# Projections in 32-column pieces, and row-maximum products on 32x32 tiles, in a gated cross-attention kernel

## What was changed

In the steps of keys and values each product with 128 stationary columns becomes four with 32, written to the four 32-row parts of the bank, and the order of the three products of a pair becomes high by high, low by high, high by low (stationary by moving). Each product of a set becomes four of 32 rows and 32 columns, so 16 for a set. The first chunk's keys and the queries keep their products. Steps that change: 28; products with their weight loads: 336 become 1344, and 112 become 448.

```diff
@@ -607,7 +607,12 @@
                 if kind == "K" and at == 0 and k % HALF == 0:
 
                     pe.wait_ge(split_lo[f"c{c}"], k // HALF + 1)
-                last = pair_product(pe, bank, left, right, [k], start=(k == 0), stop=(k == KT - 1))
+                (w_high, w_low), (high, low) = left(k), right(k)
+                for i, (w, to) in enumerate(((w_high, high), (w_low, high), (w_high, low))):
+
+                    for col in range(0, P, W):
+                        last = pe.matmul(bank[col:col + W], w[:, col:col + W], to, start=(k == 0 and i == 0),
+                                         stop=(k == KT - 1 and i == 2))
                 if k == KT - 1:
                     last.then_inc(bank_filled, 1)
                 if k == 0 and n == TURN_STEP:
@@ -676,8 +681,10 @@
                 if i > 0 and h == HG - 1:
                     pe.wait_ge(set_free, HG * i)
                 rows = slice(h * W, (h + 1) * W)
-                last = pe.matmul(banks[:, RING + h, :], out_h[rows, hi_buffer("Q", 0), g, s * P:(s + 1) * P],
-                                 out_h[rows, hi_buffer("K", c), g, :], start=True, stop=True)
+                for at in range(0, P, W):
+                    last = pe.matmul(banks[at:at + W, RING + h, :],
+                                     out_h[rows, hi_buffer("Q", 0), g, s * P + at:s * P + at + W],
+                                     out_h[rows, hi_buffer("K", c), g, :], start=True, stop=True)
                 if h >= HG - 2:
                     last.then_inc(set_filled, 1)
 
```

## The program it belongs to

```python
# x [4,1024,512], ctx [4,2048,512], H = 16 heads of W = 32
x = x + tanh(g_xattn) * attention(layernorm(x), ctx, ctx, mask)
x = x + tanh(g_ffn) * ffn(layernorm(x))

# attention
q = heads(x_q @ Wq.T + bq); k = heads(x_k @ Wk.T + bk); v = heads(x_v @ Wv.T + bv)
scores = einsum('bhqw,bhkw->bhqk', q, k) / sqrt(W) - 10000.0 * (1.0 - mask)
h = einsum('bhqk,bhkw->bhqw', softmax(scores), v)

# ffn: a low-rank controller picks one of 64 units in each of 32 groups
quant_mask = argmax((xf @ m1) @ m2 + mb, axis=-1)
res = relu(xf . w1[picked]) . w2[picked] + b2
```

## Where the time went without the edit

| | |
|---|---|
| median of runs | 412.36 us |
| the profiled execution's own time | 411.5 us |
| its span, first to last instruction, slowest core | 409.7 us (cores: 404.5 to 409.7) |
| PE busy | 385.0 us (94%), 3327 products |
| DVE busy | 331.7 us (81%) |
| POOL busy | 247.8 us (60%) |
| ACT busy | 212.0 us (52%) |
| line 521, DVE, mask and maximum of a set's bank | x112, 718 ns mean, 73.8 us busy |
| line 679, PE, a set's product, 32x128 | x112, 384 ns mean, 14.7 us busy |

### Its profile

The page is one execution under the profiler, slowest core; times in us unless marked ns, Lnnn a source line. Parts: engine busy times, 40 slices in busy tenths (PEclk is TensorE's granted clock), DMA queues, the critical chain, the costliest instruction groups (busy, mean ns, idle before and its releaser), DMA issues.

```text
span 409.7 us, 8369 instructions; the slowest of 8 cores (404.5 to 409.7 us)
## 1 busy us (share of the span) xinstructions
PE 385.0 (94%) x3327; PEld 160.4 (39%) x3327; DVE 331.7 (81%) x652; ACT 212.0 (52%) x370; POOL 247.8 (60%) x125
## 2 busy tenths in 40 slices
PE   0979999999999999999999999999989997999996
PEld 0434343343333333333333333333364443545443
DVE  1754899899989999999999999667669999696751
ACT  3274254644446777777878777999931111111100
POOL 1062477999755999999999999999940100101010
PEclk9989999999999999999999999999999999999999
DMA  7999999999995730230006000360001141322230
GB/s 198 266 267 227 242 179 289 268 301 296 324 317 208 223 114 2 94 113 2 4 2 207 2 2 2 92 205 17 17 11 26 27 78 30 72 54 51 53 77 26
DMA packets 41271, 51.06 MB, mean 125 GB/s; under 512 B 20096, under 2 KB 29968, under 8 KB 40976
## 3 DMA queue, kind: packets, MB, share of 16 engines
q1 hardware_dynamic: 36624, 33.75, 31.4%
q0 software_dynamic: 4608, 16.78, 13.3%
HBM read 29.11 MB, written 9.44 MB: 94 GB/s over the span
## 4 chain that ended last, share of the span: by engine, by line
PE 59%; DVE 24%; POOL 6%; issue 5%; ACT 3%; DMA 2%; SPq 0%; POOLq 0%; ACTq 0%; DVEq 0%
PE banks L1004 11%; PE banks L145 11%; PE banks L147 10%; PE banks L146 10%; DVE maxima L940 9%; PE banks L1061 6%; PE banks L679 3%; DVE banks L958 3%; POOL arena L858 2%; PE banks L630 2%; PE banks L1067 2%; DVE arena L1397 2%; DMA arena<-in_ctxT 2%; POOL arena L863 2%; PE banks L648 2%
## 5 line engine op out<-in xcount | busy, mean ns | idle before, releaser
L907 ACT ACTIVATE arena<-banks 128x512 f32<-128x512 f32 x256 | 134.8, 618 | 30.9 <-PE banks L1004 29.3
L940 DVE TENSOR_REDUCE maxima<-banks 128x1 f32<-128x512 f32 x144 | 92.8, 685 | 9.1 <-PE banks L1004 9.1
L1004 PE MATMUL banks<-Q_stack,K_stack 98*32 98x512 f16 x1024 | 98.4, 381 | 0.6
L521 DVE CUSTOM_DVE_ANT_0 banks<-banks,arena 128x512 f32<-128x512 f32 x112 | 73.8, 718 | 5.9 <-PE banks L679 5.8
L1061 PE MATMUL banks<-arena,V 128*32 128x512 f32 x512 | 71.6, 594 | 0.7 <-ACT arena L893 0.7
L1004 PE MATMUL banks<-K_stack,Q_stack 97*32 97x512 f16 x576 | 65.4, 383 | 2.9 <-DVE maxima L940 2.2
L1230 POOL TENSOR_TENSOR V<-V,arena 128x512 f32<-128x512 f32 x4 | 5.1, 1267 | 92.4 <-PE banks L147 92.4
L958 DVE TENSOR_TENSOR banks<-banks,arena 128x512 f32<-128x512 f32 (+1 forms) x59 | 48.2, 818 | 10.0 <-ACT arena L907 9.8
L1004 PEld LDWEIGHTS banks<-Q_stack,K_stack 98*32 98x32 f16 x1024 | 31.6, 95 | 57.2 <-ACT arena L907 37.3
L858 POOL TENSOR_TENSOR arena<-arena 128x1536 f32<-128x1536 f32 (+1 forms) x16 | 51.2, 3199 | 3.6 <-ACT arena L907 3.4
L863 POOL TENSOR_TENSOR arena<-arena 128x1536 f32<-128x1536 f32 (+1 forms) x16 | 51.2, 3200 | 2.3
(11 more groups left out here) (141 smaller groups left out, 533.3 us busy)
## 6 DMA issues: line engine op xcount, KB each, us to landing
arena<-in_w POOLq DMA_DIRECT2D x16, 512.0 KB, 10.4
w_spilled<-arena POOLq DMA_DIRECT2D x16, 512.0 KB, 8.3
K_stack<-w_spilled SPq DMA_DIRECT2D x6, 1024.0 KB, 6.9
arena<-in_ctxT SPq DMA_DIRECT2D x8, 512.0 KB, 8.1
K_stack<-arena SPq DMA_DIRECT2D x32, 128.0 KB, 7.7
K_stack<-V SPq DMA_DIRECT2D x16, 128.0 KB, 6.4
arena<-w_spilled SPq DMA_DIRECT2D x2, 1024.0 KB, 11.0
arena<-in_WkT SPq DMA_DIRECT2D x2, 512.0 KB, 6.4
```

What stands on the lines that cost most here:

```text
L521: dve.tensor_tensor_reduce(out=bank, in0=bank, in1=mask_b[:, c * N:(c + 1) * N], scale=1.0, scalar=LOWEST, op0=ALU.add, op1=ALU.max, accum ...
L907: act.activation(probs[u % 2, jj][:, h, :], banks[:, score_bank(SCORES * u + q), :], ACT.Exp).then_inc(exp_done, 1)
L940: dve.tensor_reduce(maxima[:, g, column:column + 1], bank, AX_X, ALU.max).then_inc(slot_free, 1)
L1004: last = pe.matmul(bank[at:at + W], left(slice(at, at + W)), right, start=True, stop=True)
```

## A guess before measuring

TensorE was taken as busy throughout, with VectorE limiting what could come back. 2.1 us off in value steps, less the issue cost of more instructions, gave net 1.4 us off: 411.0 us, range 406.5 to 418.5.

## Measured

The edit cost 2.2% of the run time.

With the change the kernel takes 423.5 us (median of 4 runs, 418.6 to 427.8) against 411.5 us (4 runs, 410.4 to 413.2). The ratio is 1.0223, 95% interval 1.0182 to 1.0265: slower by about 2%, and outside the range of 406.5 to 418.5.

What follows compares the result with a forecast made beforehand.

Steps and rivals of the forecast that it cites:

- The ceiling: Stretch of 28 steps: VectorE waited 5.8 us for sets, nearly all in value steps; gain at most that, about 406.6 us.
- Pieces of 32 columns cost nothing: Key and value products: four pieces start together, the next four 0.22 us later, like one whole product; no added time.
- the set's 0.38 us overhead: Each of 28 sets: 0.38 us for entering and leaving 32-row form and uneven product starts, 10.6 us in all; most stays.
- the stagger: Four products of a set: 0.58 against 0.38 us, 0.20; may shrink, 0.15 us in 14 value steps, 2.1 us off before issue costs.
- Strongest way to the other side: Set's 16 loads and products, or fourfold instructions under full DMA, too slow: 0.25 us in 28 steps, 7 us; slower 0.28.

## Review

### Why the prediction was wrong

**The whole is the slowest of eight.** The breaks differ from core to core and run to run. One core of that profile spanned 409.6 us, no more than the slowest core before the change (409.7); another took 420.6, and that one sets the time of the kernel. A mean loss of 8.6 us in the stage (94.3 against 85.7) becomes 10 us and more in the result.

**Step by step.**

- *The ceiling: VectorE waited 5.8 us for the sets, so no more can come back.* It was not put to the test, since nothing came back.
- *Pieces of 32 columns cost nothing.* Right for the array: 48 pieces take 2.71 us, twelve whole products 2.70. Wrong for the kernel, and this is the step that failed. It was read from a stretch of the attention where the DMA engines were all but idle (share 0.01 from 150 to 160 us) and used for one where they were full (0.96 to 1.00). What the step left out is that each piece and its load must be fetched. With the pieces alone, and the sets whole, the kernel took 413.65 us, 0.9% slower, with breaks of up to 2.9 us in the middle of the products.
- *Most of the set's 0.38 us overhead stays, the stagger of its products (0.20 us of it) may shrink in the steps that make values: 1.4 us off, net.* No gain came, and the stagger was misread. It is not an overhead of the form: the fourth product waits until VectorE has taken the previous set's last maximum (it ended at 90.55 us, the set had begun at 90.47, its fourth product started at 90.67). In nine of 28 sets VectorE is ahead and there is no stagger; the next product then follows 0.33 us after the set's start, not 0.51, so the overhead is 0.31 + 0.33 - 0.22 - 0.22 = 0.20 us, and 28 x 0.38 = 10.6 us overstated it. With the products whole and the sets as 16 products, such a free set took 0.04 to 0.05 us more and a held one the same; the stage took 86.3 us, 0.6 us more than before, and the kernel 411.49 us (ratio 1.0011, interval 0.9978 to 1.0044). The Trainium skill (TensorEngine Tiling (Array Packing), section Key Properties) says that a change of the tiling mode drains the engine. The trace fits that, with 0.31 us before and 0.33 us behind the start of a free set where a product costs 0.22; no run here separates a drain from other costs of the change.
- *Strongest way to the other side: loads and products of a set, or the fourfold stream of instructions under full DMA load, 7 us.* The second half is what happened. It was priced as 0.25 us in each of 28 steps, evenly; it is a few breaks of 0.1 to 3.4 us at block ends, some with a clock penalty behind them, and 12 us in sum (423.5 against 411.5). It had 0.28 of the chances, shared with other ways. The trace before could have given it more: a packet of about 256 instructions lasted 25 us before (eight steps of 3.2 us) and would have to come every 6.4 us after, through the same full engines.

The Trainium skill (Runtime: NRT & Kernel Launch, section Instruction fetch mechanics) states that instructions are refilled in blocks of 16 KiB, 256 instructions, and that the cost of crossing a block is mostly hidden. The size agrees with the 16 KB packets here. That it is hidden agrees with the kernel before (0.2 to 0.3 us idle a core, whatever the reason) and not with the changed one (4.9 us a core); the measurement decides.

**What the clock did not do.** The first profile had stretches at 0.81 of the clock. Taken again on another chip the changed kernel had none, breaks at the same places and of the same mean (4.9 us a core), and the same time within its spread. Nor do four streams of moving rows at once bring the clock down by themselves: with the products in four and the sets whole the mean was 0.995 or more on every core.

**What stays open.** The records give the time when an instruction packet moves, not when it was asked for. That it queues behind the data is inferred from its coming late only where the engines are full; which of the streams stands in front of it was not separated, nor at what share of the engines it begins. The packet itself is hardly slower there: on the slowest core its record lasts 0.9 to 1.8 us between 40 and 130 us, and 0.9 to 1.5 us later on. Moving the stores of the query and key rows out of the stretch around 55 us, where every core broke even with the weights' traffic cut, was not tried. A run meant to show the same with plain waits in place of the pieces did not tell, since the waits alone slowed every product to 0.9 us.

### What to carry to other kernels

Count instructions as well as array time: cutting a product into pieces that run side by side was free for the array here, but each piece brings a load and a product that must be fetched. Where a block of 256 lasted only 6.4 us under a full DMA load, TensorE starved (4.9 us a core); at 7.9 us a block it did so less (1.2 us a core), and at 14.7 us not at all. A price read in a stage with idle DMA engines has to be checked again for a stage where they are full. In a timeline, idle time put down to "issue" in the middle of a run of equal products, at spacings of 256 instructions, is the mark of it, and even a wait that the profile puts down to another engine may belong to that series.

### What was not expected of the hardware

- TensorE went on 1.3 to 2.0 us after the record of its instruction packet had ended, in all 38 breaks of the changed kernel's second profile (for example 54.5 to 56.11 and 65.4 to 67.00 us).
- A long break does not always bring the clock down: with the products in four and the sets whole, one core stayed at full clock behind a break of 2.93 us, and another fell to 0.5 for 3.4 us behind one of 2.87 us.
- A set of sixteen products of 32x32 took 0.43 to 0.45 us as shown, and one of four of 32x128 0.39 or 0.40, where neither waited for VectorE; the next 128-row product came 0.37 or 0.38 and 0.33 us after the start.
- Eight instructions of waiting on a semaphore long reached, before each product, made the products come every 0.9 us instead of every 0.22: some 0.1 us each (0.9 / 8).
